# A new order of the second attention's stages: shared pieces and first batches

### What does this kernel compute?

```python
x = x + jnp.tanh(g_xattn[0]) * _L0_xattn_ref(_layernorm(x), ctx_1024, ctx_1024, mask, ...)
x = x + jnp.tanh(g_ffn[0])   * _L0_ffn_ref(_layernorm(x), up, gate, down, router, w_up_s, w_gate_s, w_down_s)
x = x + jnp.tanh(g_xattn[1]) * _L1_xattn_ref(_layernorm(x), ctx_1024, ctx_1024, pad, ...)
x = x + jnp.tanh(g_ffn[1])   * _L1_ffn_ref(_layernorm(x), tile_sigs, W, b)
...
# _L0_ffn_ref: one expert for each row, and a shared expert for all
y = jnp.einsum('bc,be->bc', ye, onehot)
ys = silu(x_ @ w_gate_s.T) * (x_ @ w_up_s.T) @ w_down_s.T
return y + ys
# _L1_xattn_ref: 16 heads of 8, 77 keys
scores = einsum('bhqd,bhkd->bhqk', q, k) * scale + rel_bias
attn = softmax(where(pad, neg, scores))
out = einsum('bhqk,bhkd->bhqd', attn, v) @ Wo + bo
# _L1_ffn_ref: the best of eight signatures chooses the map
idx = argmax(x @ sign(tile_sigs).T)
out = (x @ W[idx] + b[idx])
```

### Which lines change?

The four lists of the second attention get new lags and a new order; no stage is added, taken away or changed. On TensorE the pieces 0 to 8 and 10 come in turns 0 to 4, before `norm_T` of batch 0 in turn 5; pieces 9 and 11 follow in turns 7 and 8. On VectorE `stats2` has lag 4 in place of 0, so products 0, 1, 2, 3 and 5 and the addition 4 come ahead of batch 0's statistics. On ScalarE silus 0 to 5 come ahead of `norm2`. On GpSimd `keys` of batch 0 moves behind `inv2`, and `values` goes one turn later against `stream`. For later batches the cyclic order of the stages is nearly the old one: TensorE has `norm3_T` before `scores(0)`, and `maps(0)` before `probs_T(2)`.

```diff
         pipeline(pe, B, [
-            (weigh(0), 9), (shared(7, 8), 8), (weigh(1), 9), (weigh(2), 9), (weigh(3), 9), (signature, 11),
-            (shared(11), 10), (maps(1), 11), (queries, 7), (shared(5), 7), (shared(10), 9), (probs_T(0), 8),
-            (heads_T, 9), (probs_T(1), 8), (scores(0), 7), (shared(9), 8), (mixed_T, 9), (norm3_T, 10),
-            (probs_T(2), 8), (shared(6), 7), (shared(2, 3), 5), (probs_T(3), 8), (project, 9), (shared(1), 2),
-            (maps(0), 10), (norm_T, 6), (scores(1), 7), (shared(0), 0), (shared(4), 6)])
+            (shared(9), 7), (maps(1), 10), (shared(11), 8), (shared(0), 0), (queries, 6), (probs_T(0), 7),
+            (heads_T, 8), (probs_T(1), 7), (norm3_T, 9), (shared(1), 0), (scores(0), 6), (mixed_T, 8), (maps(0), 9),
+            (probs_T(2), 7), (project, 8), (shared(3), 1), (probs_T(3), 7), (norm_T, 5), (scores(1), 6),
+            (shared(7, 8), 3), (weigh(0), 7), (shared(2), 0), (shared(4), 1), (weigh(1), 7), (weigh(2), 7),
+            (shared(5), 1), (shared(10), 4), (weigh(3), 7), (shared(6), 2), (signature, 9)])
...
         pipeline(act, B, [
-            (probs_T(1), 5), (mixed_T, 6), (norm3_T, 7), (shared(6), 5), (shared(4), 4), (norm2, 3), (shared(2), 3),
-            (shared(7), 5), (probs_T(2), 5), (probs_T(3), 5), (shared(3), 3), (first_maps, 7), (norm_T, 3),
-            (exps(0), 4), (shared(0), 0), (heads, 5), (shared(5), 4), (queries, 3), (shared(1), 0), (norm3, 6),
-            (probs_T(0), 4)])
+            (shared(3), 3), (norm3_T, 8), (probs_T(0), 6), (probs_T(1), 6), (shared(2), 2), (mixed_T, 7), (norm2, 4),
+            (first_maps, 8), (probs_T(2), 6), (probs_T(3), 6), (shared(6), 5), (norm_T, 4), (shared(0), 0),
+            (exps(0), 5), (heads, 6), (shared(1), 0), (shared(4), 3), (norm3, 7), (shared(5), 3), (shared(7), 5),
+            (queries, 4)])
...
         pipeline(dve, B, [
-            (shared(3), 1), (shared(11), 4), (shared(9), 3), (stats2, 0), (mix, 3), (shared(4), 1), (shared(0), 0),
-            (shared(10), 3), (shared(1), 0), (shared(7), 2), (shared(6), 2), (pick, 5), (narrow, 5), (bias(0), 1),
-            (maxima(0), 1), (residual, 3), (shared(2), 0), (shared(8), 2), (shared(5), 1), (stats3, 3), (bias(1), 1),
-            (choose, 4), (maxima(1), 1)])
+            (pick, 10), (shared(11), 9), (shared(5), 3), (shared(0), 0), (shared(3), 2), (mix, 8), (shared(10), 6),
+            (narrow, 10), (shared(1), 0), (shared(8), 7), (shared(6), 5), (shared(9), 7), (bias(0), 6),
+            (maxima(0), 6), (residual, 8), (shared(2), 1), (stats3, 8), (bias(1), 6), (shared(4), 1), (stats2, 4),
+            (shared(7), 4), (choose, 9), (maxima(1), 6)])
...
         pipeline(pool, B, [
-            (stream, 0), (inv3, 4), (keys, 0), (subtract, 2), (inv2, 0), (total, 5), (values, 1), (with_bias, 1)])
+            (inv2, 1), (subtract, 3), (values, 3), (keys, 1), (total, 6), (with_bias, 2), (stream, 0), (inv3, 4)])
```

### Where does the old version spend its time?

The page is one execution under the profiler, slowest core; times in us unless marked ns, Lnnn a source line. Parts: engine busy times, 40 slices in busy tenths (PEclk is TensorE's granted clock), DMA queues, the critical chain, the costliest instruction groups (busy, mean ns, idle before and its releaser), DMA issues. The chain is left out here.

```text
span 480.6 us, 12305 instructions
## 1 busy us (share of the span) xinstructions
PE 435.7 (91%) x3340; PEld 296.8 (62%) x3340; DVE 350.0 (73%) x1146; ACT 305.1 (63%) x981; POOL 341.9 (71%) x789
## 2 busy tenths in 40 slices
PE   5968786878999999958999999999999999999972
PEld 5868785654666666646665666666656666666641
DVE  2989999837643444415689989989999899898862
ACT  2746675431225555516778888788788887887840
POOL 6565677877764555556488888888888888888630
PEclk9989899878999999979899999999999999999997
DMA  8985380013213343110000000000000000000000
GB/s 224 200 129 147 92 249 17 24 39 79 58 45 105 106 121 89 51 40 11 8 12 18 19 23 13 24 24 13 24 20 16 25 13 23 24 19 8 12 12 12
DMA packets 34052, 26.30 MB, mean 55 GB/s; under 512 B 8113, under 2 KB 31281, under 8 KB 33953
## 3 DMA queue, kind: packets, MB, share of 16 engines
q1 hardware_dynamic: 30992, 20.00, 17.0%
q0 software_dynamic: 2272, 4.67, 2.9%
q10 hardware_dynamic: 720, 0.83, 0.7%
HBM read 17.42 MB, written 8.39 MB: 54 GB/s over the span
## 5 line engine op out<-in xcount | busy, mean ns | idle before, releaser
L1460 ACT ACTIVATE wgu<-wgu,top 128x77 f32<-128x77 f32 x256 | 67.2, 354 | 0.0
L1427 PE MATMUL bank<-w,xn3T 128*128 128x512 f32 x128 | 65.3, 591 | 0.0
L1037 POOL DMA_INDIRECT routed<-ys,to x39 | 37.4, 960 | 30.7 <-issue 20.2
L1558 DVE TENSOR_TENSOR wgu<-bank,biasQ 128x616 f32<-128x616 f32 x64 | 49.9, 780 | 5.4 <-PE bank L1358 5.4
L1368 PE MATMUL bank<-cst,wgu 128*128 128x128 f32 x320 | 50.9, 274 | 1.3 <-ACT wgu L1460 1.2
L1567 DVE TENSOR_REDUCE top<-wgu 128x8 f32<-128x616 f32 x64 | 50.9, 795 | 1.2
L1470 ACT ACTIVATE PRT<-bank 128x512 f32<-128x512 f32 (+1 forms) x128 | 48.0, 426 | 0.9 <-PE bank L1368 0.7
L1358 PE MATMUL bank<-KB,QT 32*128 32x308 f32 x256 | 44.0, 421 | 0.0
L1236 DVE TENSOR_TENSOR hid<-actg,bank 128x256 f32<-128x256 f32 x39 | 16.4, 421 | 37.6 <-ACT actg L1150 37.6
L1686 POOL TENSOR_TENSOR wgu<-wgu,top 128x616 f32<-128x616 f32 x32 | 39.2, 1225 | 5.2 <-DVE top L1567 5.0
L1103 PE MATMUL bank<-wgu,xsT 128*128 x78 | 40.3, 598 | 0.4 <-ACT xsT L1145 0.4
(11 more groups left out here) (234 smaller groups left out, 1205.1 us busy)
## 6 DMA issues: line engine op xcount, KB each, us to landing
xs<-sorted_x SPq DMA_DIRECT2D x39, 64.5 KB, 1.9
wgu<-in_wgu SPq DMA_DIRECT2D x4, 512.0 KB, 4.5
y<-routed SPq DMA_DIRECT2D x32, 64.0 KB, 1.8
out<-res SPq DMA_DIRECT2D x32, 64.0 KB, 1.7
ctxT<-in_ctxT SPq DMA_DIRECT2D x16, 77.0 KB, 3.7
mask<-in_mask SPq DMA_DIRECT2D x16, 77.0 KB, 4.2
wdn<-in_wdn SPq DMA_DIRECT2D x2, 512.0 KB, 4.7
X<-in_x SPq DMA_DIRECT2D x1, 768.0 KB, 5.8
```

The source lines that it names most:

```text
L1037: nc.gpsimd.indirect_dma_start(routed, bass.IndirectOffsetOnAxis(ap=to[:, t:t + 1], axis=0), ys[t % WAYS][:, :], None).then_inc(st_y[t % W ...
L1427: nc.tensor.matmul(bF[:, :], xn3T[u][:, :], w2[:, first:first + HT, :], start=False, stop=True).then_inc(s["f"], 1)
L1460: last = nc.scalar.activation(SC[u][:, head, :], SC[u][:, head, :], ACT.Exp, bias=top[u][:, head:head + 1])
L1558: nc.vector.tensor_tensor(half(SC[u][:, k, :]), bSS.rearrange("p c (h k) -> p c h k", h=HG), half(biasQ[:, k, :]), ALU.add).then_inc(s["sb ...
```

### What were the times without the change?

| what | value |
|---|---|
| time before, median of 3 runs | 484.62 us (483.55 to 484.79) |
| the profiled execution: time, span | 482.38 us, 480.6 us |
| TensorE (PE) busy in the span | 435.7 us, 91% |
| VectorE (DVE) busy | 350.0 us, 73% |
| GpSimd (POOL) busy | 341.9 us, 71% |
| ScalarE (ACT) busy | 305.1 us, 63% |

### What was expected?

The prediction took the second attention after its ramp to be bound by TensorE. Minus 6 us of pieces, plus 3 for a later first transpose, plus 1 for waits made 2 us less: 482.6 us, range 478.5 to 486.5.

### What happened to the run time?

New time over old: 1.0069, so slower.

The changed kernel took 488.21 us (median of 20 runs, 482.01 to 492.31) against 483.33 us for the kernel before (20 runs, 478.64 to 486.40). The ratio is 1.0069, with a 95% interval of 1.0036 to 1.0103: slower by about 0.7%.

What follows compares the result with a forecast made beforehand.

Steps and rivals of the forecast that it cites:

- The order there hardly changes, so I count nothing for the steady part: Second attention after its ramp, TensorE busy throughout a late 20 us stretch: order hardly changes, so 0 us counted.
- The drain: End of the second attention, after the steady part: nothing counted for it.
- The hand-over: From shared products to first batches: VectorE's 6.2 us wait goes, with TensorE's 3.61 us idle; the part that can move.
- the sum: Ramp of the second attention: minus 6, plus 3, plus 1, so 2 us less.
- The first transpose: First rows' transpose on TensorE in the ramp: near 221, charged as plus 3 us.
- the first statistics: VectorE in the ramp: five products and an addition run first, at low TensorE clock, so statistics come 3 to 4 us later.
- 6 us of pieces: TensorE's ramp: six shared pieces at about 1.0 us each leave it, a gain of about 6 us.
- 1 us had been charged: Ramp with less filling: the first two batches' waits, such as 1.28 us for the second QT, get longer; plus 1 us.
- The way to the other side: Ramp: low clock until 222 or later, first transpose 6 us late, emptier ramp eats the rest; about 487 us; slower 0.23.

Runs made afterwards that it cites:

- second trace: The changed kernel run again as it is, nothing changed, for another trace; 487.22 us, beside 482.66 us for the kernel before.

### Why was the prediction wrong?

It forecast a gain of 2 us and a range of 478.5 to 486.5 us. The kernel took 488.2 us and became slower, by 0.69% (0.36% to 1.03%).

**The main cause.** In the changed kernel a batch takes 7.67 us in the steady part, in place of 7.39 us: 27 intervals of 0.28 us are 7.6 us lost. The new GpSimd list puts `with_bias`, which writes the tile x2b, right behind `total`, which adds the last feed-forward's rows to x3. There are two buffers of x2b, so `with_bias` must wait until VectorE's `residual` has read the older one, and `residual`, which writes x3, must wait for the `total` just done. GpSimd, with 6.97 us of work a batch, so idles another 0.70 us in each, and this closed loop is longer than TensorE's turn. With a third x2b buffer and nothing else changed, GpSimd's wait went, the interval fell to 7.42 us, and the kernel took 476.9 us, 1.1% less than the kernel before. That run shows the cause. In the kernel before, `values` stood between the two stages and covered most of the round trip; 0.36 us of waiting were left. Part of GpSimd's 6.97 us is new as well: the four pieces of `values` take 1.35 us in place of 1.08, as the first now starts while VectorE's `narrow` still runs. What that slowing adds by itself was not separated; it was still there with the third buffer (1.34 us).

**The step that failed** is "The order there hardly changes, so I count nothing for the steady part". It looked at whether TensorE was full before the change, and at how many stages changed places. TensorE was full, but GpSimd beside it waited for VectorE in only 0.36 and 0.23 us of each 7.39, so it had about 0.6 us to spare. On GpSimd the order had changed for every batch: `values` and `keys` had moved ahead of `total`, and `total` and `with_bias` had become neighbours. Such a swap adds no stage, but its wait can use up the margin of 0.6 us, and did.

**The drain**, the time from the last transpose to the end, for which nothing was counted either, took 37.0 us in place of 35.1 (36.0 in a second trace, 34.9 with the third buffer): 1 to 2 us more. Its cause was not looked into.

**The hand-over**, from the first shared gate-up to the first batches, was read rightly. The 3.61 us in which TensorE stood idle went, and ten of the twelve shared pieces came ahead of the first transpose. From the first gate-up to the fifth transpose it took 35.9 us in both traces in place of 38.5, 2.6 us less where the sum said 2. That the two agree is partly luck, as the terms below show, and the figure hangs on the granted clock: in these three traces it fell to between 0.50 and 0.60 in the stretch from 20 to 24 us after the first gate-up, while in two other runs with the changed TensorE list, where it did not fall there, the same way took 33.2 and 33.6 us.

**Its terms** were off in both directions. The first transpose was put about 3 us later and came 0.5 us later against the first gate-up. The gate-ups fell from 1.06 us a half to 0.59 after about 4 us, as the granted clock rose from 0.71 (208 to 212 us) to 0.87 and then 1.00, so the first statistics came 1.9 us later and not 3 to 4. And a delay of the statistics was not one of the transpose: before, the normalised rows were ready at 215.99 us, but TensorE was busy with gate-ups and transposed them at 218.00. (In the second trace, at a granted clock of 1.00 from the first gate-up on, the first transpose came 1.0 us earlier than before.) In return the emptier turns of the ramp held more waits: 6 us of pieces left them, and with the 0.5 us added 2.6 us remained, so about 2.9 us went into waits and low clock, where 1 us had been charged.

**The way to the other side** that the prediction named, a late first transpose at low clock, did not occur. The time came out near the 487 us that it gave for that, by another way and so by chance.

**What stays open.** From the first gate-up on, the two traces of the changed kernel are 6.9 and 5.9 us longer than the one of the kernel before, and 0.69% is only 3.3 us. The changed kernel's runs spread from 482.0 to 492.3 us, and none of the fastest was traced. A way to the fifth transpose of 33.2 to 33.6 us would give them 2.3 to 2.7 us, which is an estimate.

**The other lists.** In the changed kernel TensorE's `queries` wait for VectorE's `choose` by about 0.2 us a turn. VectorE's new order, with `stats2` ahead of `choose`, is not the cause: with the third buffer that wait went, though VectorE's order stayed. With VectorE's old steady order in the changed kernel the interval even rose to 8.54 us (511.8 us), since GpSimd's `inv2` then waits for `stats2` inside the loop. Nor is GpSimd's list to be undone alone: with it as before the interval was 7.69 us (488.4 us), the loop open, but the last instruction of `choose` 0.27 us longer, beside GpSimd's `keys`, just where `queries` wait for it. And GpSimd's new list alone, in the kernel before, took 8.78 us a batch (521.9 us). Here each engine's order fits only the others' that it was made with.

### What carries over to other kernels?

A change of order in a steady pipeline is to be followed around its loops: for each wait on a free buffer, see which stage of the other engine it waits for, what that one waits for, and whether work of one's own stands in between. An engine that is not the bottleneck, but has less to spare than one round trip (here 0.6 us against 0.70 us), can become it when two stages that meet over another engine come to stand side by side. Here a third buffer of one small tile (64 KB over 128 partitions) brought the interval back from 7.67 to 7.42 us, and the time from 488.2 to 476.9 us, of which about 2.7 us go with the clock in the ramp. The third buffer was not tried with the old order, where TensorE was full.

### What did the runs show of the hardware?

VectorE's instructions became longer beside GpSimd's, but not all. The first part of `narrow` (line 1616), which narrows four map results to two by a mask, reads that mask and its data from SBUF. Here it is in the kernel before, where GpSimd's `subtract` (line 1686) is over when it starts; in the changed kernel, where it starts 0.41 us before `subtract` ends; and in the changed kernel with VectorE's old order, where it starts 1.05 us before that (ns, least, median and most):

```profile
L1616 DVE COPY_PREDICATED V<-bits,V x24: 447/449/453, 266.5 to 436.5; 128x256 f32<-128x256 uint32 x24
```

```profile
L1616 DVE COPY_PREDICATED V<-bits,V x23: 654/712/780, 265.5 to 434.7; 128x256 f32<-128x256 uint32 x23
```

```profile
L1616 DVE COPY_PREDICATED V<-bits,V x21: 1279/1359/1367, 262.8 to 434.1; 128x256 f32<-128x256 uint32 x21
```

In the last two, in every turn from 260 to 440 us, it ended 0.30 to 0.31 us after `subtract`, however long before that it had started. In one turn of the changed kernel `subtract` ran from 349.10 to 350.33 us and `narrow` from 349.92 to 350.63. In one turn with VectorE's old order:

```profile
348.14 1.22 POOL L1686 TENSOR_TENSOR wgu<-wgu,top 128x616 f32<-128x616 f32 x1
```

```profile
348.31 1.36 DVE L1616 COPY_PREDICATED V<-bits,V 128x256 f32<-128x256 uint32 x1
```

It looks as if it waited for the end of the GpSimd instruction that had started first. That one kept its 1.22 us in all three kernels. The other way round, a piece of `values` took 298 to 312 ns before and up to 483 ns in the changed kernel, where the first starts while `narrow` still runs. The maxima, which read one tile, stayed at 780 to 797 ns in every run, whatever GpSimd did. The Trainium skill, "GPSIMD Engine Reference", section "Key points", says that GpSimd shares its SBUF interfaces with VectorE and that contention arises with VectorE instructions in a two-port mode or with two SBUF inputs. The traces agree as far as they go: 449 ns became 712 and 1359 ns with two SBUF inputs. So an order of one engine also decides which instructions of the other it slows.
